# Second feed-forward's last tiles: two ScalarE statistics passes, column-half signals, and score broadcasts placed between column sums

## The diff under test

ScalarE computes mean and variance of tiles 12, 13 and 14 in the second half's last block: a pass with Identity that sums, a pass with Square that sums, and a rescaling of the mean. VectorE keeps the router dot products, and the statistics of tile 15, taken by column halves. The signal of the down products is raised once per column half, and VectorE waits for each half. In both routings the broadcasts of groups 2, 1 and 0 stand on TensorE before the column sums of J = 13, 11 and 10, and the diagonal of group 0 stands on VectorE before step 11.

```diff
@@ SIGNALS
-    [('a_wv0', 16), ('ab_xrl0', 64), ('ab_m_dmm', 32)],
+    [('a_wv0', 16), ('ab_xrl0', 64), ('ab_m_dmm', 64)],
+    [('ab_m_lst', 3)],
@@ mod_vector
+            else:
+                v.wait_ge(sem('ab_m_lst'), at('ab_m_lst', 3))
...
-            for g in (3, 2, 1, 0):
+
+            def score_diag(g):
                 v.tensor_tensor(out=sdg[:, g * 512:(g + 1) * 512].rearrange('p (q t) -> p q t', q=4),
...
+            for g in (3, 2, 1):
+                score_diag(g)
             for J in range(NT - 1, -1, -1):
+                if J == 11:
+                    score_diag(0)
                 rank_step(J)
@@ mod_tensor
-            for g in (3, 2, 1, 0):
+            def score_rows(g):
                 t.wait_ge(sem(V + 'sdiag'), at(V + 'sdiag', 4 - g))
                 t.matmul(bc[:, g * 512:(g + 1) * 512], lhsT=cS['ones32'][:, :], rhs=sdg[:, g * 512:(g + 1) * 512],
                          start=True, stop=True).then_inc(sem(V + 'bc'), 1)
+
+            score_rows(3)
             for J in range(NT - 1, -1, -1):
+                if J in (13, 11, 10):
+                    score_rows(2 - (13, 11, 10).index(J))
@@ mlp_vector
-                for tt in range(4 * tb, 4 * tb + 4):
+                for tt in range(NT - 1 if tb == NTB - 1 else 4 * tb, 4 * tb + 4):
                     v.bn_aggr(ag2[:, 2 * tt:2 * tt + 2], bn12[:, 12 * tt:12 * tt + 12])
...
                         for nh in range(2):
+                            v.wait_ge(sem(V + 'm_dmm'), at(V + 'm_dmm', 8 * gidx + 2 * ttl + nh + 1))
+                            v.drain()
+                            xh = x_tok[:, tt * D + nh * 512:tt * D + (nh + 1) * 512]
                             src = psA[4 + ttl % 2][:, 0:512] if nh == 0 else psR[:, ttl % 2 * 512:ttl % 2 * 512 + 512]
...
+                            v.tensor_tensor(out=xh, in0=src, in1=xh, op=ALU.add).then_inc(sem(V + 'm_xadd'), 1)
+                            if fh == 1 and tt == NT - 1:
+                                v.drain()
+                                v.bn_stats(bn12[:, 12 * tt + 6 * nh:12 * tt + 6 * nh + 6], xh)
-                        if fh == 1:
+                        if fh == 1 and tb < NTB - 1:
                             tile_stats(tt)
+                        elif fh == 1:
+                            v.drain()
+                            router_dot_tile(v, 1, tt, tt)
@@ mlp_scalar
+            s.wait_ge(sem(V + 'm_pev'), at(V + 'm_pev', total(V + 'm_pev')))
+            for tt in range(NT - 4, NT - 1):
+                xt, mean, var = x_tok[:, tt * D:(tt + 1) * D], ag2[:, 2 * tt:2 * tt + 1], ag2[:, 2 * tt + 1:2 * tt + 2]
+                s.wait_ge(sem(V + 'm_xadd'), at(V + 'm_xadd', 2 * (NT + tt + 1)))
+                s.drain()
+                s.activation(out=gate_t[:, 3 * D:4 * D], in_=xt, func=AF.Identity, scale=1.0 / (32.0 * D), accum_out=mean)
+                s.drain()
+                s.activation(out=gate_t[:, 3 * D:4 * D], in_=xt, func=AF.Square, scale=-1.0 / 32.0, bias=mean, accum_out=var)
+                s.drain()
+                s.activation(out=mean, in_=mean, func=AF.Identity, scale=32.0).then_inc(sem(V + 'm_lst'), 1)
@@ mlp_tensor
-                        ii.then_inc(sem(V + 'm_dmm'), 1)
+                            ii.then_inc(sem(V + 'm_dmm'), 1)
```

More of the change, by code:

```diff
@@ L1745, in mlp_vector @@
                     for ttl in range(4):
-                        v.wait_ge(sem(V + 'm_dmm'), at(V + 'm_dmm', 4 * gidx + ttl + 1))
-                        v.drain()
                         tt = tb * 4 + ttl
@@ L1751, in mlp_vector @@
                         for nh in range(2):
+                            v.wait_ge(sem(V + 'm_dmm'), at(V + 'm_dmm', 8 * gidx + 2 * ttl + nh + 1))
+                            v.drain()
+                            xh = x_tok[:, tt * D + nh * 512:tt * D + (nh + 1) * 512]
                             src = psA[4 + ttl % 2][:, 0:512] if nh == 0 else psR[:, ttl % 2 * 512:ttl % 2 * 512 + 512]
-                            v.tensor_tensor(out=x_tok[:, tt * D + nh * 512:tt * D + (nh + 1) * 512], in0=src, in1=x_tok[:, tt * D + nh * 512:tt * D + (nh + 1) * 512], op=ALU.add).then_inc(sem(V + 'm_xadd'), 1)
-                        if fh == 1:
+                            v.tensor_tensor(out=xh, in0=src, in1=xh, op=ALU.add).then_inc(sem(V + 'm_xadd'), 1)
[3 more added lines that the diff above has]
+                        if fh == 1 and tb < NTB - 1:
                             tile_stats(tt)
+                        elif fh == 1:
+                            v.drain()
+                            router_dot_tile(v, 1, tt, tt)
                     if fh == 1:
@@ L1855, in mlp_gpsimd @@
                 if tt == NT - 1:
-                    g.wait_ge(sem(V + 'm_dmm'), at(V + 'm_dmm', 4 * NTB))
+                    g.wait_ge(sem(V + 'm_dmm'), at(V + 'm_dmm', 8 * NTB))
                     load_down(1)
```

## The computation

```python
x = x + attn_a(layernorm(x), Wq, Wk, Wv)
x = x + ffn(layernorm(x), w_router, W1, b1, W2, b2)      # first routing
x = x + attn_b(layernorm(x), ...)   # delta rule, then x + (silu(h@w_gate) * (h@w_up)) @ w_down
x = x + ffn(layernorm(x), w_router, W1, b1, W2, b2)      # second routing

def ffn(h, ...):                    # mixture of depths
    scores = h @ w_router
    top_scores, top_idx = top_k(scores, S // 2)          # 1024 of 2048 tokens
    sel = take(h, top_idx)
    upd = sigmoid(top_scores) * (gelu(sel @ W1 + b1) @ W2 + b2)
    return h.at[top_idx].add(upd)
```

## Where the time went without the edit

| what | value |
|---|---|
| measured times | 1849.47, 2058.43 and 2065.69 us (median 2058.43) |
| profiled execution | 1851.55 us, span 1850.0 us on its slowest core (core 2) |
| spans of the 8 cores | 1841.6 to 1850.0 us |
| TensorE, VectorE, ScalarE busy | 1656.9, 897.6, 703.4 us (90%, 49%, 38%) |
| TensorE busy and granted clock, 1555 to 1560 us | 3.62 of 5.00 us, clock 1.00 |
| 1560 to 1567.3 us | 0.00 of 7.30 us, clock 0.72 |
| 1567.3 to 1574 us | 6.66 of 6.70 us, clock 0.54 |
| 1574 to 1598 us | 5.79 of 24.00 us, clock 0.56 |

### One profiled run, no edit

How to read it: one execution, slowest core, us unless ns; L and a number is a source line. 1 busy time by engine, 2 the same in 40 slices (tenths; PEclk the granted TensorE clock), 3 DMA queues, 4 the chain that set the end, 5 groups by cost and what they waited for, 6 DMA issues and landing times.

```text
span 1850.0 us, 24038 instructions; the slowest of 8 cores (1841.6 to 1850.0 us)
## 1 busy us (share of the span) xinstructions
PE 1656.9 (90%) x8440; PEld 802.8 (43%) x8440; DVE 897.6 (49%) x1680; ACT 703.4 (38%) x1077; POOL 191.5 (10%) x243
## 2 busy tenths in 40 slices
PE   1999999943999996999999999999999998499997
PEld 1444444412644443545544444444444443354443
DVE  4899998897112236166434333442223545621122
ACT  4799998258331114402333222431111112724210
POOL 2222222110100013000000000000010000100002
PEclk8999999975999997999999999999999998599999
DMA  9876676555566659900101010764266000374356
GB/s 272 249 259 229 227 250 170 104 91 149 103 116 100 106 135 205 230 1 1 46 1 47 1 46 1 137 110 85 46 110 118 1 1 29 125 227 75 63 91 91
DMA packets 70644, 205.77 MB, mean 111 GB/s; under 512 B 4288, under 2 KB 4352, under 8 KB 70528
## 3 DMA queue, kind: packets, MB, share of 16 engines
q0 software_dynamic: 39424, 93.86, 29.4%
q1 hardware_dynamic: 31104, 110.38, 17.8%
HBM read 229.12 MB, written 33.82 MB: 142 GB/s over the span
## 4 chain that ended last, share of the span: by engine, by line
PE 69%; ACT 10%; DVE 6%; DMA 5%; issue 4%; ACTq 3%; DVEq 2%; SPq 1%; POOL 0%; POOLq 0%
PE v_h1ps L1096 12%; PE v_h2ps L1110 11%; PE mlp_a L1789 6%; PE ab_bank L1632 6%; PE mlp_a L1801 6%; ACT scr_s L463 4%; ACT scr_s L458 3%; PE ab_bank L1670 3%; PE ab_bank L1577 3%; PE ab_bank L1584 3%; PE ab_big L1558 3%; PE ab_bank L1527 3%; PE mlp_r L1816 3%; PE mlp_a L1816 3%; PE ab_bank L1645 2%
## 5 line engine op out<-in xcount | busy, mean ns | idle before, releaser
L1096 PE MATMUL v_h1ps<-m_sel_fm,m_w 128*128 128x512 bf16 (+1 forms) x1152 | 229.2, 361 | 2.2 <-DVE m_sel_fm L998 1.3
L547 PE MATMUL yps<-ring,diag 128*128 128x512 f32 x448 | 203.4, 606 | 28.4 <-POOL diag L423 28.4
L1110 PE MATMUL v_h2ps<-m_w,m_h1q 128*128 128x512 bf16 x1024 | 222.3, 379 | 0.0
L1041 ACT ACTIVATE m_h1q<-v_h1ps,fb_s 128x512 bf16<-128x512 f32 (+1 forms) x144 | 92.2, 641 | 284.4 <-PE v_h1ps L1096 284.4
L1016 DVE SCALAR_TENSOR_TENSOR m_acc<-v_h2ps,w_sel,m_acc 128x512 f32<-128x512 f32 x96 | 72.0, 751 | 257.6 <-PE v_h2ps L1110 200.0
L1096 PEld LDWEIGHTS v_h1ps<-m_sel_fm,m_w 128*128 128x128 bf16 x1152 | 114.1, 100 | 112.9 <-issue 2.7
L631 DVE SCALAR_TENSOR_TENSOR scr_v<-ring,wvs_bc 128x1024 bf16<-128x1024 f32 x128 | 153.3, 1216 | 1.2 <-DMA ring<-x_all 0.8
L1110 PEld LDWEIGHTS v_h2ps<-m_w,m_h1q 128*128 128x128 bf16 x1024 | 100.3, 98 | 120.7
L1773 ACT ACTIVATE gate_prod<-mlp_a 128x512 bf16<-128x512 f32 x64 | 38.3, 599 | 265.6 <-PE mlp_a L1789 265.4
L547 PEld LDWEIGHTS yps<-ring,diag 128*128 128x128 f32 x448 | 84.2, 194 | 125.5 <-issue 125.5
L1743 DVE TENSOR_TENSOR gate_prod<-mlp_a,gate_prod 128x512 bf16<-128x512 f32 x64 | 44.3, 692 | 143.5 <-PE mlp_a L1801 143.1
(11 more groups left out here) (282 smaller groups left out, 2250.5 us busy)
## 6 DMA issues: line engine op xcount, KB each, us to landing
ring<-x_all SPq DMA_DIRECT2D x64, 1024.0 KB, 8.5
m_w<-fW POOLq DMA_DIRECT2D x16, 2048.0 KB, 15.8
sel_dram<-m_xn SPq DMA_DIRECT2D x32, 264.0 KB, 2.1
y_dram<-x_tok SPq DMA_DIRECT2D x4, 2048.0 KB, 23.8
x_tok<-y_dram SPq DMA_DIRECT2D x16, 512.0 KB, 4.5
x_tok<-y_dram POOLq DMA_DIRECT2D x16, 512.0 KB, 5.8
out<-x_tok SPq DMA_DIRECT2D x4, 2048.0 KB, 16.7
x_tok<-x_all POOLq DMA_DIRECT2D x14, 512.0 KB, 6.6
```

Of the source, the lines that this page charges most:

```text
L547: ii = t.matmul(yps[tt % 2][:, h * 512:(h + 1) * 512], lhsT=diag_of(n), rhs=x_tile(n)[:, h * 512:(h + 1) * 512], start=(n % B == 0), stop= ...
L1041: s.activation(out=h1q[:, ft * D + r0:ft * D + r0 + w], in_=h1ps[n % 4][:, 0:w], func=AF.Gelu_apprx_tanh, bias=fb1_s[:, q * 8 + ft:q * 8 + ...
L1096: ii = t.matmul(h1ps[n % 4][:, 0:w], lhsT=w1[:, dt * D + ft * P:dt * D + (ft + 1) * P], rhs=sel_fm[:, dt * D + r0:dt * D + r0 + w], start= ...
L1110: ii = t.matmul(h2ps[m % 4][:, :], lhsT=h1q[:, ff * D + rt * P:ff * D + (rt + 1) * P], rhs=w2[:, ff * D + h * 512:ff * D + (h + 1) * 512], ...
```

## A guess before measuring

Bound by a serial chain, not TensorE: waiting for the scores, then following VectorE's ranking. Savings of 3.0 + 2.0 + 2.1 = 7.1 us from 1849.5 to 1851.6 us give 1843.5 us, range 1838 to 1849.5.

## Timing with the edit

New time over old: 0.9958, so close to no change.

The changed kernel took 1843.3 us (median of ten runs), the kernel before 1852.53 us beside it. In four of the ten runs of either kernel, and in the profiled one after, the cores of one die ran at a lower granted clock and the run was longer, so the ratio compares the other six of each (medians 1842.7 and 1850.3 us) and all readings of the profile after are of its undisturbed die (cores 0 to 3). The ratio is 0.9958, 95% interval 0.9948 to 0.9968: on 1850 us that is 7.8 us less, between 5.9 and 9.6. Core 2 is shown, as before.

A forecast was written before the change was run, and what follows sets the result against it.

The forecast's parts named there:

- VectorE's backlog held back the scores: Last block: VectorE, carrying every tile's adds, statistics and dot product, begins the last add at 1561.03, the product ending at 1558.62.
- The size, 3.0 us: Last down product to the variances' reciprocal: add starting at about 1558.8, about 3.0 us left, to 1561.8; 3.0 us saved.
- ScalarE ends in time: Last block: ScalarE, perhaps 2.7 us a tile against TensorE's 3.45, signals its third tile near 1559, before it is wanted.
- The way to a slower end: ScalarE switches tables each pass (third signal near 1566), broadcasts stall the steps after them: nothing saved, about 2 us added, 1852 us.
- The gain of the rankings: Both routings, broadcasts spread out: step 13 runs at once, a little returns at steps 11 and 8; 2.0 and 2.1 us saved.
- the 2.1 us of the first ranking: First routing: 2.1 us saved by spreading the broadcasts, with the same code as the second routing.

## Looking back

### Why the prediction was right

The prediction was 1843.5 us and the time was 1843.3 us. Its sum was 3.0 us from the statistics and 2.0 and 2.1 us from the two rankings, 7.1 us in all. Stretch by stretch the traces show 2.69, 2.06 and 1.99 us, 6.74 in all; the ratio of the times, 0.9958 (0.9948 to 0.9968), is 5.9 to 9.6 us. That the two times agree to 0.2 us is luck: the interval alone is 3.7 us wide.

**The main cause.** In two places a serial chain was held up by work that could stand elsewhere, and both pieces were moved off it. VectorE fell behind TensorE in the last block, and the scores waited for it. The kernel before on core 2, VectorE's second add of a tile and TensorE's second down product:

```profile
1549.08 0.68 DVE L1753 TENSOR_TENSOR x_tok<-mlp_r,x_tok 128x512 f32<-128x512 f32 x1
...
1549.82 1.89 PE L1816 MATMUL mlp_r<-wd_buf,gate_prod 128*128 128x512 bf16 x8
...
1553.03 0.68 DVE L1753 TENSOR_TENSOR x_tok<-mlp_r,x_tok 128x512 f32<-128x512 f32 x1
...
1553.27 1.89 PE L1816 MATMUL mlp_r<-wd_buf,gate_prod 128*128 128x512 bf16 x8
...
1557.09 0.68 DVE L1753 TENSOR_TENSOR x_tok<-mlp_r,x_tok 128x512 f32<-128x512 f32 x1
```

The adds are 3.95 and 4.06 us apart, the products 3.45. And in the ranking, where VectorE compares the tiles' scores in steps 15 down to 0 and TensorE sums the columns of each comparison, the four broadcasts of the scores held TensorE for 5 to 7 us while step 13 waited for column sums queued behind them (3.78 us in the second ranking on core 2, none with the broadcasts spread out). The two rankings (one per routing) gave more of the gain (4.05 us) than the statistics (2.69 us). With the broadcasts moved alone the kernel took 0.998 of its time and the two rankings fell from 28.06 and 28.03 us to 26.22 and 26.33; with the statistics moved alone it took 0.9989 and the stretch from the last down product to the reciprocal fell from 6.22 to 3.53 us, the rankings hardly changed. The product of the two ratios, 0.9969, agrees with 0.9958 within the intervals.

**VectorE's backlog held back the scores: right.** And it was ScalarE that removed it. With statistics on ScalarE but tiles signalled whole, the stretch was 4.36 us. With column halves but all statistics on VectorE it was 6.33 us, no shorter than the 6.22 before. The halves (one signal for each column half of a tile's down products) give 0.83 us, and only once VectorE has caught up.

**The size, 3.0 us: a little too large.** The prediction took the last add to start some 0.2 us after the product and about 3.0 us from there to the reciprocal of the variances. The add started 0.34 us after, because VectorE had just ended the first half's statistics, and from there it took 3.18 us (1551.04 to 1554.22), because a drain now stands between statistics and dot product, which start 0.77 us apart instead of 0.59.

**ScalarE ends in time: right.** It was put at 2.7 us a tile, ending nearly 3 us ahead of need; it took 2.73 us for the third tile (1548.22 to 1550.95) and ended 3.27 us ahead. The way to a slower end that the prediction named, a table load at each pass, did not occur: the trace has no table load between Silu of the block and the end of the third tile, and the one behind it, for the square root, took 1.28 us in ScalarE's free time. The Trainium skill, page "ScalarE: Activation LUTs", section "Table sets: the hidden batching unit", states that cheap functions such as identity are in every table set; the trace agrees, as Identity needed no load behind Silu. Square, which the section does not place, needed none here either. The section "What ACT_TABLE_LOAD costs" of that page gives about 1283 ns for the load and about 1380 ns for a drain with it; the trace has the 1.28 us, but the pass before ends 0.02 us ahead of the load and the next activation starts at once (load at 1550.97, activation at 1552.26), so here no such drain shows.

**The gain of the rankings: right in sum, by two errors that offset.** The prediction counted 2.0 of the 3.78 us of step 13's wait as won, so about 1.8 us were to come back at steps 11 and 8, whose column sums would stand behind later broadcasts. On the core that it read, 1.1 us came back, all at step 11. Step 8 did not wait, because the last broadcast took 1.10 us, not the 1.68 that was put, so this core won 2.75 us in the second ranking and not 2.0. Where the last broadcast took longer, step 8 did wait: 0.28 us behind one of 1.59 us (core 0), and 0.76 us behind one of 2.06 us on a core of the kernel with only the broadcasts moved. And most other cores had less to win, because their four broadcasts had taken less than the 6.71 us of this one: 6.20 in the mean of all eight, 5.10 at the least. The mean gain over cores came out at 2.06 us, so its agreement with 2.0 is partly luck. For the 2.1 us of the first ranking the prediction gave no row of its own; it measured 1.99.

**What the clock has to do with it.** The row of stretches on core 2 of the changed kernel (start:end, length, busy us of TensorE, its weight loads, VectorE, ScalarE, GpSimd; granted clock; DMA share; GB/s):

```profile
core 2: us, PE busy (x) PEld busy (x) DVE busy (x) ACT busy (x) POOL busy (x), PEclk, DMA share, GB/s
1550.70:1556.75 6.05, 0.00 (x1) 0.03 (x1) 4.89 (x16) 3.20 (x6) 0.00 (x0) 0.75 0.00 0
1556.75:1562.16 5.41, 4.41 (x14) 1.58 (x15) 4.06 (x17) 5.41 (x6) 0.00 (x0) 0.50 0.40 150
1562.16:1564.10 1.94, 1.94 (x13) 0.71 (x11) 1.79 (x7) 1.94 (x3) 0.00 (x0) 0.54 0.67 260
1564.10:1566.00 1.90, 1.44 (x21) 0.81 (x18) 1.90 (x9) 1.90 (x3) 0.00 (x0) 1.00 0.56 208
```

After a pause of 6.05 us the first three broadcasts ran at a granted clock of 0.50 to 0.54, 1.2 of 2.4 GHz, at about 2 us each; the last, after TensorE had worked on and off for 7 us, at 1.00 in 1.10 us. The Trainium skill, page "TensorE: Matmul & The Clock Gate", section "What's actually happening", gives the same two levels, 1.2 and 2.4 GHz. The clock is not the cause of the gain. With only the broadcasts moved TensorE's pause stayed at 8.76 us and the first broadcast ran at 0.50, and the second ranking still fell from 28.03 to 26.33 us; with only the statistics moved the pause fell from 8.72 to 6.03 us, and the ranking still took 27.76 us. What the clock changes is the size on a single core: how long the four broadcasts take in the kernel before, and how much comes back at step 8 in the changed one.

### What to carry to other kernels

When an in-order engine queues work that is needed late ahead of work that releases its consumer, put each piece just before the step that first reads it; price the places where it comes back at both levels of the clock, and on all cores, not on the slowest one alone. Before splitting a signal into halves, see whether the waiting engine is waiting at all: an engine that was behind gained nothing here from earlier signals (6.33 us against 6.22), and once another engine has taken work from it they are worth the overlap less the drains that they add.

### What was not expected of the hardware

- The same four broadcasts took from 5.10 to 6.71 us over the cores in the second ranking of one execution of the kernel before, though TensorE's pause ahead of them was 8.71 to 8.73 us on every core, and the whole ranking followed: 26.92 us on the core of the first, 28.53 on that of the second. The granted clock tells the two apart: 0.50 on both over the first 1.70 us of the broadcasts, then 0.65 on the fast one and 0.50 on the other over the next 1.70 us, and 1.00 and 0.59 over what was left. A microsecond of gain or loss on one core can be this alone.
- Each drain between two 128x512 operations of VectorE cost 0.17 us (an add and a statistics pass with a drain between them start 0.78 us apart, two passes without one 0.61). With the waits that come with the halves this was enough that the kernel with halves and no help from ScalarE came out at 6.33 us from the last down product to the reciprocal, where the one without halves had 6.22.
